# One load for the dense weight, behind the adapter rows, and later parameter loads, in a Mamba block on eight cores

## The edit

The dense weight comes in one load with one semaphore, behind `cat` and `cbt`. The adapter product stands first on TensorE, with the block of warming products (`keep_awake`) now behind it; the gated adapter part opens the four accumulators, and the dense products close them, column block by column block, so that each block of h is announced as it is through. `cw` and `cb` are issued by ScalarE behind its copies of h, `dcol` and `ncol` behind its softplus steps. The loads of the projection weights, two of them in halves, stay as they are.

```diff
--- before.py
+++ after.py
@@ -233,7 +233,7 @@
         x_loaded, lang_loaded, cat_loaded = sem("x_loaded"), sem("lang_loaded"), sem("cat_loaded")
         crt_loaded, label_loaded = sem("crt_loaded"), sem("label_loaded")
         hpar_kept, label_ready, label_done = sem("hpar_kept"), sem("label_ready"), sem("label_done")
-        cwt_loaded, cbt_loaded = [sem(f"cwt_loaded{i}") for i in range(KT)], sem("cbt_loaded")
+        cwt_loaded, cbt_loaded = sem("cwt_loaded"), sem("cbt_loaded")
         head_loaded, conv_loaded, par_loaded = sem("head_loaded"), sem("conv_loaded"), sem("par_loaded")
         wdt_loaded, w_loaded = sem("wdt_loaded"), [sem(f"w_loaded{i}") for i in range(W_SLOTS)]
         w_begun = {i: sem(f"w_begun{i}") for i in HALVED}
@@ -322,11 +322,9 @@
                                        ).then_inc(turned[u % TURN_SLOTS], 16)
 
             sy.dma_start(xT[:], x_t).then_inc(x_loaded, 16)
-            for k in range(KT):
-                sy.dma_start(cwt[:, k, :], cond_wt[:, k, :]).then_inc(cwt_loaded[k], 16)
-                if k == 1:
-                    sy.dma_start(cat_[:], cond_at).then_inc(cat_loaded, 16)
+            sy.dma_start(cat_[:], cond_at).then_inc(cat_loaded, 16)
             sy.dma_start(cbt[:], cond_bt).then_inc(cbt_loaded, 16)
+            sy.dma_start(cwt[:], cond_wt).then_inc(cwt_loaded, 16)
             sy.dma_start(wdt[:], in_wdt).then_inc(wdt_loaded, 16)
             for i in range(W_SLOTS):
                 load_w(i)
@@ -587,10 +585,6 @@
             act.dma_start(lab_i[:], row_of(label_id)).then_inc(label_loaded, 16)
             act.dma_start(hrow[0:1, :], row_of(dt_bias)).then_inc(head_loaded, 16)
             act.dma_start(hrow[1:2, :], row_of(a_log)).then_inc(head_loaded, 16)
-            act.dma_start(cw[:], conv_w).then_inc(conv_loaded, 16)
-            act.dma_start(cb[:], conv_b).then_inc(conv_loaded, 16)
-            act.dma_start(dcol[:], d_col).then_inc(par_loaded, 16)
-            act.dma_start(ncol[:], norm_col).then_inc(par_loaded, 16)
             act.wait_ge(route, 4)
             A(st["e"][:], st["diff"][:], ACT.Exp).then_inc(route_exp, 1)
             act.wait_ge(label_done, 1)
@@ -599,6 +593,8 @@
             for o in range(0, KT, 2):
                 act.wait_ge(h_done, o + 1)
                 A(hT[:, o, :], psC[o][:, 0:SEQ], ACT.Copy).then_inc(h_kept[0], 1)
+            act.dma_start(cw[:], conv_w).then_inc(conv_loaded, 16)
+            act.dma_start(cb[:], conv_b).then_inc(conv_loaded, 16)
 
             act.wait_ge(hpar_kept, 1)
             act.wait_ge(dt_done, 1)
@@ -611,6 +607,8 @@
             A(lg[:], ex[:], ACT.Ln, bias=ones[:, 0:1]).then_inc(dt_act, 1)
 
 
+            act.dma_start(dcol[:], d_col).then_inc(par_loaded, 16)
+            act.dma_start(ncol[:], norm_col).then_inc(par_loaded, 16)
             act.wait_ge(conv_loaded, CONV_LOADS)
             conv_in(0, bc_index(0) + 1)
 
@@ -1017,26 +1015,14 @@
                 M(psS[0][:, 0:P], xT[:, k, :], wide_rt[:, k, :], start=k == 0, stop=False)
             pe.wait_ge(route, 2)
             M(psS[0][:, 0:P], keep_src[0:1, :], lang_row[:], start=False, stop=True).then_inc(logits_done, 1)
-            keep_awake(WARM_LOAD)
-
-            def dense(k, banks):
-
-                pe.wait_ge(cwt_loaded[k], 16)
-                for o in banks:
-                    M(psC[o][:, 0:SEQ], cwt[:, k, o * P:(o + 1) * P], xT[:, k, :], start=k == 0, stop=False)
-
-            dense(0, range(KT))
-            dense(1, range(KT))
             pe.wait_ge(cat_loaded, 16)
             for k in range(KT):
                 last = M(psS[1][:, 0:P], xT[:, k, :], cat_[:, k, :], start=k == 0, stop=k == KT - 1)
             last.then_inc(low_done, 1)
-            dense(2, range(KT))
-            dense(3, range(0, 2))
+            keep_awake(WARM_LOAD)
             pe.wait_ge(consts, 7)
             pe.wait_ge(gated_done, 1)
             turn(psT[:, 0:SEQ], gated[:].rearrange("p e r -> p (e r)"), ident[:]).then_inc(gated_turned, 1)
-            dense(3, range(2, KT))
             pe.wait_ge(head_loaded, HEAD_LOADS)
             turn(psO[:, 3 * P:3 * P + 2], hrow[:], ident[0:2, 0:2])
             pe.wait_ge(label_ready, 1)
@@ -1044,7 +1030,12 @@
             pe.wait_ge(hg_done, 1)
             pe.wait_ge(cbt_loaded, 16)
             for o in range(KT):
-                M(psC[o][:, 0:SEQ], cbt[:, o * P:(o + 1) * P], Hg[:], start=False, stop=True).then_inc(h_done, 1)
+                M(psC[o][:, 0:SEQ], cbt[:, o * P:(o + 1) * P], Hg[:], start=True, stop=False)
+            pe.wait_ge(cwt_loaded, 16)
+            for o in range(KT):
+                for k in range(KT):
+                    last = M(psC[o][:, 0:SEQ], cwt[:, k, o * P:(o + 1) * P], xT[:, k, :], start=False, stop=k == KT - 1)
+                last.then_inc(h_done, 1)
 
             def project_halves(i, ps):
```

## What the kernel has to compute

```python
def _L0_cond_ref(x, language_ids, W, Wr, A, B):          # x 128x512 on a core
    base = jnp.einsum('btd,od->bto', x, W)                # dense, 512x512
    logits = jnp.einsum('btd,ed->bte', x, Wr)
    ...                                                   # +5 for the language, top 2, softmax
    h = jnp.einsum('btd,erd->bter', x, A)                 # adapter rows, 8 x 16
    lora_out = jnp.einsum('bter,bte,eor->bto', h, gates, B)
    return base + 2.0 * lora_out                          # the h of the kernel

def _mamba2(hidden_states, in_proj_w, conv_w, conv_b, dt_bias, A_log, D, norm_weight, out_proj_w):
    proj = hidden_states @ in_proj_w.T                    # 512 -> 18560
    gate, hBC, dt = jnp.split(proj, [INTER, INTER + CONV_DIM], axis=-1)
    hBC = silu(causal_conv4(hBC, conv_w, conv_b))         # 4 taps a channel
    dt = jax.nn.softplus(dt + dt_bias)
    ...                                                   # scan, gating with D, grouped norm
    return normed @ out_proj_w.T
```

## The kernel as it stood

| | |
|---|---|
| measured, median of 3 runs | 267.82 us (267.33 to 268.19) |
| the profiled execution | 267.07 us, span of its slowest core (core 4) 265.3 us |
| spans of the eight cores | 262.8 to 265.3 us |
| busy shares of the span, core 4 | PE 97%, DVE 80%, ACT 56%, POOL 33% |
| the load queue of SyncE | 71.46 MB, 86.9% of the DMA engines' time |
| data rate, slices 1 to 8 (6.6 us each), core 4 | 100, 264, 314, 276, 303, 335, 333, 327 GB/s |
| granted clock 10 to 12, 12 to 14, 14 to 16 us, core 4 | 0.83, 0.50, 0.81 |
| the same on cores 0, 2, 3 and 7 | 1.00 |
| first projection starts, core 4 | 18.5 us |

### Its profile

One profiled execution on the slowest core, in us unless ns is written; L12 is line 12 of the kernel. 1 busy time (PEld: TensorE's weight loads), 2 busy tenths in 40 slices (PEclk: granted clock), 3 DMA queues, 4 the chain that ended last, 5 costly groups with the idle time before them and its releaser, 6 DMA issues.

```text
span 265.3 us, 5140 instructions; the slowest of 8 cores (262.8 to 265.3 us)
## 1 busy us (share of the span) xinstructions
PE 256.8 (97%) x1881; PEld 208.1 (78%) x1881; DVE 213.5 (80%) x536; ACT 148.9 (56%) x304; POOL 86.4 (33%) x137
## 2 busy tenths in 40 slices
PE   8699999999999999999999999999999999999995
PEld 6599999998878787969696969696978787646443
DVE  5125879979899789969995999599969997992684
ACT  0227556787373729585647663864567448773340
POOL 3006020004435061508451523344243521292240
PEclk9889999999999999999999999999999999999999
DMA  5999999999999999999999999999999986912001
GB/s 100 264 314 276 303 335 333 327 343 333 329 332 327 335 229 352 332 331 346 293 336 327 330 268 348 322 314 345 315 346 292 339 261 219 258 30 64 8 1 40
DMA packets 22794, 72.27 MB, mean 272 GB/s; under 512 B 11237, under 2 KB 11665, under 8 KB 16241
## 3 DMA queue, kind: packets, MB, share of 16 engines
q1 hardware_dynamic: 21897, 71.46, 86.9%
q10 hardware_dynamic: 728, 0.29, 0.4%
q0 software_dynamic: 144, 0.20, 0.3%
HBM read 69.33 MB, written 0.37 MB: 263 GB/s over the span
## 4 chain that ended last, share of the span: by engine, by line
PE 88%; DVE 4%; DMA 4%; ACT 1%; POOL 1%; issue 1%; SPq 0%; DVEq 0%; POOLq 0%
PE psG L1067 24%; PE psH L1067 22%; PE psO L1147 19%; PE psY L1119 6%; DMA cat<-cond_at 4%; PE psT L1110 3%; PE psH L1147 3%; PE psS L1096 3%; PE psH L1057 1%; DVE cv L771 1%; POOL gs L517 1%; PE psY L1233 1%; PE psS L1032 1%; PE psS L1233 1%; PE psH L1292 1%
## 5 line engine op out<-in xcount | busy, mean ns | idle before, releaser
L1067 PE MATMUL psG<-hT,wq 128*128 128x128 f32 x576 | 67.3, 275 | 0.1
L1067 PEld LDWEIGHTS psG<-hT,wq 128*128 128x128 f32 x576 | 65.9, 192 | 0.6 <-DVE cv L771 0.3
L1067 PEld LDWEIGHTS psH<-hT,wq 128*128 128x128 f32 x512 | 59.5, 192 | 2.0
L1067 PE MATMUL psH<-hT,wq 128*128 128x128 f32 x512 | 59.8, 275 | 0.0
L771 DVE SCALAR_TENSOR_TENSOR cv<-psH,cw,cv 128x127 f32<-128x127 f32 (+2 forms) x216 | 56.7, 336 | 0.9 <-ACT cv L530 0.9
L1147 PE MATMUL psO<-wo,xn 128*128 128x512 f32 x112 | 51.7, 604 | 0.0
L530 ACT ACTIVATE cv<-psH,cb,cw 128x128 f32<-128x128 f32 x72 | 27.0, 456 | 33.9 <-PE psH L1067 31.8
L401 POOL TENSOR_TENSOR sq<-sq 128x256 f32<-128x256 f32 x15 | 11.1, 741 | 106.0 <-ACT sq L566 106.0
L1147 PEld LDWEIGHTS psO<-wo,xn 128*128 128x128 f32 x112 | 20.1, 189 | 22.3 <-issue 22.3
L786 DVE TENSOR_TENSOR_SCAN LM<-psS,keep_gt 128x512 f32<-128x512 f32 x32 | 37.2, 1203 | 0.0
L560 ACT ACTIVATE xn<-xg,ncol 128x128 f32<-128x128 f32 x64 | 20.4, 388 | 15.5 <-DVE xg L811 15.5
(11 more groups left out here) (236 smaller groups left out, 297.3 us busy)
## 6 DMA issues: line engine op xcount, KB each, us to landing
wq<-in_w SPq DMA_DIRECT2D x34, 1024.0 KB, 20.4
wo<-out_w SPq DMA_DIRECT2D x16, 1024.0 KB, 21.4
raw<-w_gate_up SPq DMA_DIRECT2D x11, 512.0 KB, 20.5
raw<-w_down SPq DMA_DIRECT2D x4, 704.0 KB, 18.7
wq<-in_w SPq DMA_DIRECT2D x4, 512.0 KB, 13.9
gu_s<-ws_dram SPq DMA_DIRECT2D x1, 1408.0 KB, 7.5
cwt<-cond_wt SPq DMA_DIRECT2D x4, 256.0 KB, 9.2
c2wt<-cond_wt SPq DMA_DIRECT2D x1, 1024.0 KB, 6.4
```

The costliest lines, as they stand in the source:

```text
L1067: last = M(ps[:, t * P:(t + 1) * P], wq[i % W_SLOTS][:, k, t * P:(t + 1) * P], hT[:, k, :], start=k == 0, stop=k == KT - 1)
```

## Timing with the edit

The edit cost 3.3% of the run time.

| | before | after |
|---|---|---|
| median, 6 runs each | 267.39 us (266.99 to 268.19) | 276.09 us (275.78 to 277.12) |
| ratio | | 1.0331, 95% interval 1.0304 to 1.0357 |
| profiled execution | 267.07 us | 275.79 us |
| span of the slowest core (core 4 in both) | 265.3 us | 274.1 us |
| mean granted clock of the eight cores | 0.994 to 1.000 | 0.980 to 0.987 |

The account below looks back on a forecast made before the run. With TensorE 97% busy behind the first 30 us, shifts there reach the end; the load queue, not h, binds the first projection. Terms -1.1 + 0.2 = -0.9 us gave 266.9 us, range 265.6 to 269.3 us.

Parts of the forecast that it names:

- when the parameters land: First convolution: cw and cb, issued near 16 us, land at 23 to 25 us against its start at 22.35 us; 0.2 us charged.
- a slack of 1.45 us: First convolution's result on the kernel before: there at 27.89 us, used at 29.34 us.
- the sum: Whole kernel: -1.1 us for the earlier first projection and +0.2 us for the convolution, giving -0.9 us.
- the rival: Parameters land behind 25 us, or the clock falls in the dense-weight wait, dense products at half speed: 269.3 us; slower, chance 0.30.
- the path to h: Start to first projection: dense weight lands at 12.5 to 13 us; slowest core gains a little over 1 us, others 0.4 to 0.8.
- the 264 KB of parameters taken from in front: Load queue ahead of the first projection's weight: moving 160, 40, 32 and 32 KB away saves 0.75 us at about 350 GB/s.
- the slices I named: Slices 3 to 8 of the load queue, where it was taken to move at 350 GB/s or so.

## Looking back

### Why the prediction was wrong

The change had two halves. One put the dense weight into a single load, the adapter products ahead of the dense ones, and so made h earlier; the other issued the convolution's parameters cw (160 KB) and cb (40 KB) from ScalarE's queue only behind h. I predicted 266.9 us, a gain of 0.9 us; the kernel takes 276.09 us, 3.3% more than before.

**The main cause.** The parameters came so late that TensorE stood for 4.6 to 7.6 us, by core, ahead of the first gram product, the first that uses the convolution's result. On the slowest, cb, issued at 16.03 us, landed at 30.3 us; ScalarE had waited 9.97 us for it, TensorE then stood 7.56 us ahead of the first gram product, and ran the gram product and the fourth projection at half clock. In the kernel before, with nothing moved but the issue of the parameters, the time was 276.56 us (ratio 1.0345); in the changed kernel with nothing but the parameters put back to the front it was 266.61 us (ratio 0.9973). So this one move is the whole loss.

**The step that failed: when the parameters land.** I took 8.5 and 9.7 us, their times from issue to landing at the kernel's start, and put the landing at 23 to 25 us; I charged 0.2 us for it, as the convolution's result has a slack of 1.45 us. Even for that landing 0.2 us was too little: the result follows the start of the convolution by 5.54 us, so it would have come at 28.5 to 30.5 us, and the product that needs it had moved forward by 1.1 us to 28.2 us, which leaves a wait of 0.3 to 2.3 us. But the landing was the large miss. At the start the other queue was only beginning to fill; at 16 us about 4 MB of projection weights stood in it unmoved (8 MB issued by 8.7 us, less 4 MB by the rates up to 16 us, an estimate). There cw took 9.3 to 11.0 us and cb 11.4 to 14.5 us on the eight cores. On core 4 this has two parts. No packet of ScalarE's queue moved before 20 us, though cw was issued at 15.65 us; why stays open. From then on each further load of 128 rows came 3.7 to 4.4 us behind the one before it (at 26.6, 30.3, 34.1 and 38.5 us), whether it had 40 or 32 KB, as the queues took turns row by row: 79 packets of SyncE's against 78 of ScalarE's from 26 to 28 us. SyncE's took 0.37 us each there (79 packets at 92.4% of 16 engines), so 8 turns, an even share of 128 rows for each of 16 engines, are at least 3.0 us (an estimate). A test by size agrees: cw and cb in one load, the same 200 KB in half as many rows, landed after 9.7 to 11.1 us and gave 271.38 us.

The Trainium skill, page "DMA: Bandwidth & Descriptors", section "Queues, rings and completion order", says that each DMA engine goes round the queues that have work for it, a packet at a time. The even counts agree with that, if a packet is what the profile counts as one: in the packet times of core 4 from 24 us, a row of 1,280 bytes (0.055 us) starts as a row of 8 KB (0.309 us) ends, and the next row of 8 KB starts as it ends. The section's typical packet, 9 to 17 descriptors, does not fit this if a row is one descriptor, and the measurement decides.

**What the sum lacked: the clock behind the gap.** I had a fall of the clock only as the rival's story, for the wait on the dense weight. It came elsewhere: TensorE idle for 7.56 us, the granted clock at 0.50 (1.2 GHz) until about 41.3 us, 0.57 us lost on the gram product and 2.07 us on the fourth projection. With products that need nothing put into the gap, the fourth projection took 3.6 us in place of 5.7 us, the slowest span fell from 274.1 to 271.2 us, and the kernel took 271.32 us. The Trainium skill, page "TensorE: Matmul & The Clock Gate", section "Part 1: The HAM clock gate", says the array falls to 1.2 GHz when it has been idle and gets 2.4 GHz back with activity; the trace agrees, 0.50 behind the gap and 1.00 at 42 us. The sum is 6.44 us (the gap less the head start) + 2.64 us (clock) - 0.31 us (an old wait that is gone) = 8.77 us, against 8.8 us between the spans.

**What held: the path to h.** I put the dense weight's landing at 12.5 to 13 us and the gain on the slowest core at a little over 1 us. The weight came at 11.0 us, the slowest core's first projection started at 17.23 us in place of 18.51 us, and core 0's at 15.71 us in place of 17.55 us, with its wait for the weight gone. On the slowest core the size was about right, partly by luck. For the others I had 0.4 to 0.8 us; in the profiled executions their first projection starts from 0.4 us later to 1.8 us earlier. And the reason I had only half: I credited the 264 KB of parameters taken from in front (0.75 us at 350 GB/s; the slices I named average 315 GB/s, which gives 0.84 us). With the parameters back in front, the rate from 4 to 8 us stayed at 195 to 282 GB/s, where the kernel before had 68 to 144 GB/s; it was the dense weight, now one load of 8 KB rows behind the adapter's in place of four of 2 KB rows, that made the difference. A row took about the same time in both, 0.40 and 0.43 us on core 4, so the longer rows are the likely reason; they were not tried alone.

**What did not follow from it.** Even without the late parameters this head start hardly reaches the measured time: with the parameters in SyncE's queue, ahead of the projection weights, the kernel took 267.35 us (ratio 1.0007, 0.9979 to 1.0036). The middle core gained 0.7 us (263.85 to 263.1 us), the slowest none. In the profiled executions a core with a late clock explains that. With the parameters in SyncE's queue one core's granted clock rose to full only at 12.45 us, by the first clock record of its trace; it ran its first products at half speed (8 adapter passes in 2.08 us, not 1.16 us), began the dense products at 14.28 us, not 11.08 us, and the first projection at 18.74 us. Over the profiled executions with the new order (40 cores) five were at full speed only from 10.4 us or later, and they started the first projection at 17.15 to 18.74 us; three such cores of 16 with the old order started it at 17.25 to 17.39 us. So a core with a late clock has no head start from the change, and the slowest core sets the time. In the changed kernel with the parameters back in front the slowest core lost its time otherwise: it waited 1.41 us for the dense weight, and its clock fell under the dense products themselves (16 passes in 3.63 us), which now stand in one block behind the adapter's. That the old order, with dense products between the waits, bears such a wait better was not tried by itself; the kernel before had a stretch at half clock on its slowest core too (0.50 from 12 to 14 us).

**The rival named beforehand** (parameters behind 25 us, or half clock, for 269.3 us) had the right cause in its first clause, and less than a fifth of the rise: 1.5 us against 8.7 us.

### What to carry to other kernels

A small load's time from issue to landing holds only for the state of the queues in which it was seen. Before moving one behind a point where another queue already holds megabytes, count its rows, allow a turn of the big rows for each (here 3.7 to 4.4 us for 128 rows, behind some 4 us in which none moved), and compare the landing with the first use; a few KB that the next stage needs belong ahead of the bulk, in the bulk's own queue or at the front, or at least in as few rows as can be. And when a gap on TensorE is priced, price the half-clock stretch behind it too: here 2.6 us on top of 6.4 us.

### What the hardware showed beyond that

- A kernel that starts all eight cores at once moved 68 to 144 GB/s a core from 4 to 8 us when its 1 MB dense weight came in four loads of 2 KB rows, and 172 to 214 GB/s with one load of 8 KB rows, at a DMA share of 0.77 and 0.95 on core 4. The order of the loads differs between the two as well. With the parameters out of the way and the four loads kept it was 75 to 166 GB/s.
- In every kernel the rate falls to about 150 to 250 GB/s for some 4 us between 16 and 24 us, at a DMA share of 0.8 to 1; with cw and cb out of ScalarE's queue too (198 GB/s from 16 to 20 us). In the changed kernel the weights that come in halves, rows of 4 KB, move in that stretch on core 4: a packet took 0.15 us from 14 to 16 us, 0.40 us from 16 to 18 us, and 0.37 us for the 8 KB rows from 26 to 28 us (packet counts and shares of 16 engines). At some 0.4 us a row, rows of half the length bring half the rate. Why the short rows become that slow stays open.
- The view of the granted clock prints 1.00 where the trace has no clock record, and at the start it has none before the first rise. Core 5 of the kernel with the parameters in SyncE's queue shows 1.00 from 4 to 8 us, but its first record is the rise at 12.45 us, and until then its products take twice as long as core 4's, whose rise is at 5.47 us. There the duration of like products is the measure.
